# Expert stage of a token-routed layer: first-layer weights copied by SBUF transfers on SP's queue in place of DVE, second inversion a tile later, expert numbers of the second round loaded three a tile

## The edit

The copy of a tile's weights into `w1` leaves DVE and becomes a transfer from SBUF to SBUF that SP issues, with the same two buffers and the same condition for a free one, and PE waits for the transfer. SP therefore loads the expert numbers too: 19 when the first sorting is done, 15 ahead of tile 19. SP's loads of the weights of experts 6 and 7 now stand in the same queue, after the copies of tiles 12 and 14. `invert(1)` on PE and `route_out(1)` on DVE move from tile 11 to tile 12. PE, ACT and DVE load the second round's 15 expert numbers as three in each of tiles 14 to 18, in place of all 15 at tile 18.

```diff
--- before.py
+++ after.py
@@ -258,7 +258,7 @@
         s_above, s_cnt = sem("s_above"), sem("s_cnt")
         s_rkx, s_rank = sem("s_rkx"), sem("s_rank")
 
-        s_w1 = sem("s_w1")
+        s_w1 = [sem("s_w1_0"), sem("s_w1_1")]
         s_XT, s_xhi, s_xlo = sem("s_XT"), sem("s_xhi"), sem("s_xlo")
         s_H = [sem("s_H0"), sem("s_H1")]
         s_g = [sem("s_g0"), sem("s_g1")]
@@ -333,8 +333,22 @@
 
             each_step(body)
             sp.dma_start(wide(b2_sb[:, :, :]), b2.broadcast_to([P, 2 * E * D])).then_inc(s_b2, 16)
-            for x in range(E, 2 * E):
-                load_first(x)
+            load_first(E)
+            load_first(E + 1)
+
+            found = {}
+            sp.wait_ge(s_esplit, 2 * E)
+            sp.wait_ge(s_route, 1)
+            lookup(mybir.EngineType.SP, found, 0, TC)
+            for t in range(TT):
+                if t == TC:
+                    sp.wait_ge(s_esplit, 4 * E)
+                    sp.wait_ge(s_route, 2)
+                    lookup(mybir.EngineType.SP, found, TC, TU)
+                upto(sp, s_H[1], t - 1)
+                sp.dma_start(w1[:, t % 2, :], wide(e_w[:, ds(found[t], 1), 0:W1])).then_inc(s_w1[t % 2], 16)
+                if t in (12, 14):
+                    load_first(E + 2 + (t - 12) // 2)
 
 
         @block.gpsimd
@@ -581,9 +595,9 @@
             expert_hi(0)
             for t in range(TT):
                 par = t % 2
-                if t == TC - 1:
+                if TC - 5 <= t < TC:
                     act_e.wait_ge(s_route, 2)
-                    lookup(mybir.EngineType.Activation, found, TC, TU)
+                    lookup(mybir.EngineType.Activation, found, TC + 3 * (t - TC + 5), 3)
                 if t + 1 < TT:
                     expert_hi(t + 1)
                 if t in at_tile:
@@ -903,11 +917,6 @@
                 own(dve.tensor_copy(rkx[:, NT, :], n_over[:, :]))
                 dve.tensor_tensor(rkx[:, 0:NT, :], same[:, :, :], oh_r[:, :, 0, :], ALU.mult).then_inc(s_rkx, 1)
 
-            def copy_w1(t):
-
-                upto(dve, s_H[1], t - 1)
-                dve.tensor_copy(w1[:, t % 2, :], wide(e_w[:, ds(found[t], 1), 0:W1])).then_inc(s_w1, 1)
-
             def rows_lo(t):
 
                 dve.wait_ge(s_xhi, t + 1)
@@ -930,18 +939,16 @@
             found = {}
             dve.wait_ge(s_route, 1)
             lookup(mybir.EngineType.DVE, found, 0, TC)
-            copy_w1(0)
             own(dve.tensor_tensor(keys[:, :, :], oh_r[:, :, 0, :], spread(common, NT), ALU.mult))
             rows_lo(0)
             for t in range(TT + 2):
-                if t == TC - 1:
+                if TC - 5 <= t < TC:
                     dve.wait_ge(s_route, 2)
-                    lookup(mybir.EngineType.DVE, found, TC, TU)
+                    lookup(mybir.EngineType.DVE, found, TC + 3 * (t - TC + 5), 3)
                 if 0 <= t - 2:
                     rows_out(t - 2)
                 if t + 1 < TT:
                     rows_lo(t + 1)
-                    copy_w1(t + 1)
                 if t in at_tile:
                     piece_lo(at_tile[t])
                 if t <= LEVELS:
@@ -954,7 +961,7 @@
                     route_tiles(1)
                 if t == LEVELS + 3:
                     route_one_hots(1)
-                if t == LEVELS + 4:
+                if t == LEVELS + 5:
                     route_out(1)
 
 
@@ -1139,9 +1146,9 @@
             rows_t(0)
             for t in range(TT + 1):
                 par = t % 2
-                if t == TC - 1:
+                if TC - 5 <= t < TC:
                     pe.wait_ge(s_route, 2)
-                    lookup(mybir.EngineType.PE, found, TC, TU)
+                    lookup(mybir.EngineType.PE, found, TC + 3 * (t - TC + 5), 3)
                 if t + 1 < TT:
                     rows_t(t + 1)
                 if 1 <= t <= LEVELS:
@@ -1156,13 +1163,13 @@
                 if t == LEVELS + 2:
                     pe.wait_ge(s_ohx, 2)
                     counts(ohx, s_pre)
-                if t == LEVELS + 4:
+                if t == LEVELS + 5:
                     invert(1)
                 if t < TT:
                     x0h, x1h = xg_hi[:, par, 0:P], xg_hi[:, par, P:DX]
                     x0l, x1l = xg_lo[:, par, 0:P], xg_lo[:, par, P:DX]
                     pe.wait_ge(s_xlo, t + 1)
-                    pe.wait_ge(s_w1, t + 1)
+                    pe.wait_ge(s_w1[par], 16 * (t // 2 + 1))
                     for half in range(2):
                         upto(pe, s_g[half], t - 1)
                         for f in range(3 * half, 3 * half + 3):
```

## The computation

```python
def _expert_mix(h, route, W1, b1, W2, b2, n_exp):
    out = jnp.zeros_like(h)
    for e in range(n_exp):
        m = (route == e).astype(h.dtype)[:, None]
        out = out + m * (jax.nn.gelu(h @ W1[e] + b1[e], approximate=False) @ W2[e] + b2[e])
    return out

capacity = N // 4
pc = softmax(h @ Wsc + bsc);  route_c = argmax(pc)
dropped = rank of a token among those of its expert, by falling pmax_c, >= capacity
common = _expert_mix(h, route_c, W1c, b1c, W2c, b2c, 4) * scale_c
pu = softmax(h @ Wsu + bsu);  route_u = argmax(pu)
unique = _expert_mix(h, route_u, W1u, b1u, W2u, b2u, 4) * scale_u
out = common + dropped[:, None] * unique
```

## Baseline

| what | value |
|---|---|
| time, median of 3 runs | 357.62 us (356.26 to 357.71) |
| profiled execution: its time / its span | 356.36 us / 354.6 us |
| first matmul of an expert tile's first layer | 198.48 us from the span's start |
| PE busy, 215 to 235 us / 235 to 255 us / 295 to 315 us | 20.00 of 20.00 / 17.35 of 20.00 / 20.00 of 20.00 us |
| DVE busy in the same stretches | 15.25 / 17.14 / 8.92 us |
| granted TensorE clock in the same stretches | 1.00 / 1.00 / 1.00 |
| DMA engines' busy share in the same stretches | 0.34 / 0.38 / 0.42 |
| weight copy on DVE (L909) | 34 times, 25.6 us, mean 754 ns |
| transfers of SP's queue over the span | 17.29 MB, 14.9% of 16 engines |
| indirect transfers of POOL's queue over the span | 8.28 MB, 12.6% of 16 engines |

### Its profile

The page is one execution under the profiler, slowest core; times in us unless marked ns, Lnnn a source line. Parts: engine busy times, 40 slices in busy tenths (PEclk is TensorE's granted clock), DMA queues, the critical chain, the costliest instruction groups (busy, mean ns, idle before and its releaser), DMA issues.

```text
span 354.6 us, 9981 instructions
## 1 busy us (share of the span) xinstructions
PE 285.0 (80%) x3518; PEld 262.8 (74%) x3518; DVE 218.1 (62%) x613; ACT 193.7 (55%) x584; POOL 232.6 (66%) x303
## 2 busy tenths in 40 slices
PE   0019998999989999998520799997999899999960
PEld 0018787988878888886310699996999799999950
DVE  4667889487858787654366577779766333443410
ACT  1415887678768787777120344455577354555410
POOL 6379999999999998523701625667566566666340
PEclk9999999899989999999955599999999999999995
DMA  6806013313121303031170313232563213441000
GB/s 104 322 13 236 12 36 113 99 35 106 39 94 41 106 28 94 27 97 53 63 272 1 105 25 57 51 53 40 135 151 65 42 38 54 61 62 25 2 0 0
DMA packets 16128, 26.21 MB, mean 74 GB/s; under 512 B 4400, under 2 KB 12304, under 8 KB 16080
## 3 DMA queue, kind: packets, MB, share of 16 engines
q1 hardware_dynamic: 8784, 17.29, 14.9%
q0 software_dynamic: 7296, 8.28, 12.6%
HBM read 19.65 MB, written 7.01 MB: 75 GB/s over the span
## 4 chain that ended last, share of the span: by engine, by line
PE 51%; POOL 27%; DVE 8%; issue 5%; DMA 4%; ACT 2%; SPq 1%; POOLq 0%; DVEq 0%; ACTq 0%
PE bank L973 19%; PE bank L1179 18%; POOL xn L390 10%; POOL rstd L384 4%; POOL h L358 4%; DMA stage<-in_wqkvp 3%; POOL h L377 2%; PE bank L998 2%; PE bank L967 2%; POOL vare L382 2%; POOL base L365 2%; PE bank L1015 2%; POOL base L368 2%; PE bank L1048 2%; PE bank L968 2%
## 5 line engine op out<-in xcount | busy, mean ns | idle before, releaser
L466 POOL DMA_INDIRECT out<-y,idx_out x34 | 55.9, 1645 | 51.5 <-DVE y L927 49.9
L1179 PE MATMUL bank<-e,stage 128*128 x408 | 73.8, 331 | 0.8 <-DVE yb L923 0.8
L595 ACT ACTIVATE stage<-bank,b_sb 128x128 f32<-128x128 f32 x204 | 56.8, 367 | 25.9 <-PE bank L973 25.9
L1179 PEld LDWEIGHTS bank<-e,stage 128*128 128x128 f32 x408 | 65.5, 191 | 1.0 <-issue 1.0
L973 PE MATMUL bank<-xg_hi,w 128*128 128x128 f16 x612 | 62.2, 222 | 0.0
L973 PE MATMUL bank<-xg_lo,w 128*128 128x128 f16 x408 | 60.2, 222 | 0.0
L517 ACT ACTIVATE probs<-bank,negmax 128x128 f32<-128x128 f32 x192 | 55.3, 389 | 0.2 <-DVE negmax L674 0.2
L390 POOL TENSOR_SCALAR xn<-h,mv,rstd 128x192 f32<-128x192 f32 x64 | 52.8, 830 | 2.4 <-POOL rstd L384 1.8
L973 PEld LDWEIGHTS bank<-xg_hi,w 128*128 128x128 f16 x612 | 53.0, 99 | 0.4
L454 POOL DMA_INDIRECT xg<-xrows,idx_in x34 | 35.8, 1054 | 26.6 <-DVE idx_in L865 16.5
L923 DVE TENSOR_TENSOR yb<-bank,b_sb 128x192 f32<-128x192 f32 x34 | 12.2, 358 | 52.9 <-PE bank L1179 48.2
(11 more groups left out here) (200 smaller groups left out, 666.0 us busy)
## 6 DMA issues: line engine op xcount, KB each, us to landing
w_f<-in_wexp SPq DMA_DIRECT2D x8, 768.0 KB, 6.9
e<-in_wexp SPq DMA_DIRECT2D x8, 576.0 KB, 4.2
xrows<-xn SPq DMA_DIRECT2D x16, 128.0 KB, 1.7
out<-h SPq DMA_DIRECT2D x16, 96.0 KB, 1.7
stage<-in_wqkvp SPq DMA_DIRECT2D x2, 576.0 KB, 8.3
b_sb<-in_b SPq DMA_DIRECT2D x1, 768.0 KB, 4.5
xg<-xrows,idx_in POOLq DMA_INDIRECT x34, 2.9
out<-y,idx_out POOLq DMA_INDIRECT x34, 3.5
```

What stands on the lines that cost most here:

```text
L466: pool.indirect_dma_start(out=out, out_offset=bass.IndirectOffsetOnAxis(ap=idx_out[:, o:o + 1], axis=0), in_=y[:, o % YB, :], in_offset=No ...
L595: ins = act_e.activation(act[:, par, f * P:(f + 1) * P], bank[:, 2 * par + half, (f % 3) * P:(f % 3 + 1) * P], ACT.Gelu, bias=b1_sb[:, ds( ...
L1179: ins = pe.matmul(to, act[:, 1 - par, c * P:(c + 1) * P], wide(e_2[:, ds(found[o], 1), c * D:(c + 1) * D]), start=(c == 0), stop=(c == FC ...
```

## Measured

Change in run time: +0.85%.

The changed kernel took 360.25 us in the median of 10 runs (358.18 to 361.84), beside 356.95 us of the kernel before (10 runs, 355.56 to 358.88). The ratio is 1.0085, with a 95% interval of 1.0053 to 1.0117: slower by 0.85%, clear of the noise. The profiled execution has a span of 359.0 us, 4.4 us more than before.

A forecast was written before the change was run, and what follows sets the result against it. PE was taken to bound the expert stage, at 3.9 us a late tile. The terms -2.65 - 1.0 + 0.8 + 1.0 were summed to about -1.9 us, giving 355.6 us, range 353.5 to 359.5 us.

The forecast's parts named there:

- the two loads make tiles 13 and 15 late by about 0.5 us each: On SP's queue, 768 KB loads (6.9 us) ahead of the copies for tiles 13 and 15: 1.0 us lost together.
- DVE is off PE's path, so its 25.6 us of copies are worth nothing by themselves: Expert stage: DVE loses 34 copies of about 0.75 us, off the path of busy PE, so no gain by themselves.
- the later inversion and DVE's fewer copies together give back the 2.65 us: Before the second inversion PE waits 2.65 us for DVE's one-hots; a tile later, all of it counted as gained.
- 1.0 us gained by the expert numbers: PE's 1.65 us standstill loading 15 numbers: three a tile cost about 0.3 us, partly hidden, so 1.0 us gained.
- 0.8 us lost at the first tile: First copy not hidden: weights land near 199.3 us where PE began at 198.5 us, so 0.8 us lost.
- The rival of the forecast: Copies meet gathers and scatters, land in about 6.5 us; each tile pair stretches 0.4 us, about 362 us; slower given 0.22.

## Afterwards

### Why the prediction was wrong

The change moved the copy of each tile's first-layer weights from DVE to transfers that SP issues, put the second inversion a tile later, and loaded the second round's expert numbers three a tile. The forecast was 1.9 us faster, 355.6 us; it came out 0.85% slower, 360.25 us beside 356.95 us.

**The main cause.** SP issues in program order. Between the copies of tiles 12 and 13 stands the load of expert 6's weights (768 KB), and SP stood there until DVE had freed the load buffer at 249.55 us. So the copy of tile 13 left at 250.05 us, 2.0 us after its own buffer was free, 0.5 us behind the load, and landed 8.9 us later. PE stood 4.17 us for it, and then ran that tile at a granted clock near half for another 2.9 us: 7.1 us in the profiled execution, more than all that the change gave (2.70 us up to tile 12 and 1.84 us up to tile 18). With the same loads in buffers of their own, so that SP had nothing to wait for and the order in the queue stayed, the kernel took 353.85 us, 0.9919 of before (0.9891 to 0.9946); with the loads issued one copy later it took 354.3 us, 0.9927 (0.9903 to 0.9951).

**The step that failed: "the two loads make tiles 13 and 15 late by about 0.5 us each".** The forecast gives no working for the 0.5 us, and nothing in it prices the wait of the engine that issues both. Taken as 0.5 us, the term for tile 13 measured 4.17 us of standing and 2.9 us of slow clock; that for tile 15 measured nothing, because PE's own delay gave its copy 5.4 us behind the load. What would have shown it beforehand is the wait condition inside the load, a buffer last read by DVE's piece in tile 11, read against the time at which tile 11's first layer ends.

**The clock was not in the sum.** A wait of 4.2 us cost 7.1 us, since the tile behind it ran at the level of 1.2 GHz (0.55 granted in that stretch, 1.00 before and after). The Trainium skill's page "TensorE: Matmul & The Clock Gate", section "Part 1: The HAM clock gate", says that the throttled clock is the default and activity releases it; this trace agrees, with the lower level right after the standstill. The kernel before had waits of 2.65 and 1.65 us in the same stage and its first layers behind them took the usual 1.68 us.

**Right on balance, wrong for two copies: DVE is off PE's path, so its 25.6 us of copies are worth nothing by themselves.** With only the transfers in place, and the loads out of their way, the kernel took 357.79 us, 1.0003 of before (0.9972 to 1.0034). But two of the 34 copies, 0.67 us each, stood in the chain of waits of the kernel before, on the way to the second inversion. With the copies off DVE and the inversion in its old place PE waited 1.36 us there in place of 2.65 us; about as much was lost again to slower gathers at the first tile and to a wait of 0.66 us at tile 16.

**Right: the later inversion and DVE's fewer copies together give back the 2.65 us.** From the first tile to tile 12 the changed kernel gains 2.70 us. The later place alone, with DVE still copying, gained 1.32 us over the same tiles, as a new wait of 1.4 us for DVE came up. **Too small: 1.0 us gained by the expert numbers.** All of PE's 1.65 us went, with no idle time left in the chain. Three numbers took 0.77 us to load and not the 0.3 us of the forecast, but PE's matmuls ran on beside it, tile after tile at 3.90 us. With these two parts and no transfers the kernel took 353.37 us, 0.9905 of before (0.9871 to 0.9939).

**Right in size by luck: 0.8 us lost at the first tile.** It started 0.72 us late. PE did not wait there for the weights but for the rows of tile 1: beside the first two copies its gather landed at 198.7 us in place of 198.0 us.

**Left out: SP's own loading of 15 numbers.** SP's load of them took 3.16 us, from 279.8 us on, behind a wait for DVE's last piece of weights. So the copy of tile 19, whose buffer was free at 279.24 us, left at 283.11 us, and PE waited 0.93 us for it.

**A slip in the sum.** The terms add up to 1.85 us less, which from the 357.62 us known then is 355.8 us and not 355.6 us; nothing hangs on it.

**The rival of the forecast, copies of 6.5 us that stretch every pair of tiles, did not happen.** The copies landed in 3.6 us in the median, against 6.1 us that a tile leaves, and PE runs from tile 20 to the end with no wait for weights.

### What to carry to other kernels

Before regular transfers are put on a queue that already carries others, read the waits of the others: an engine issues in order, so one `wait_ge` for a free buffer holds back everything behind it and then releases it in a bunch. Give such a transfer a buffer that is free early, or put it behind the copy that is needed first. Moving work off an engine gives time only where another engine waits for it: here two copies of 34 were such, 1.3 us of 25.6 us. And a short standstill of TensorE can cost more than its length when the clock falls with it.

### What the runs showed of the hardware

A copy of 576 KB from SBUF to SBUF (128 rows of 4,608 bytes) landed in 3.0 us at the least and 3.6 us in the median, while a load of the same size from HBM took 4.2 us. POOL's gathers beside these copies landed in 4.0 us in place of 2.9 us. In the run with the loads a copy later the DMA engines moved 293 to 323 GB/s at a share of 0.94 to 1.01 from tile 12 to tile 15, and PE did not wait there.

How late a copy came behind a load of 768 KB went with the lead of the load: 0.5 us behind it on the same queue a copy landed in 8.9 us, 3.4 us behind it in 4.3 and 4.9 us. The lead alone does not settle it: a third copy, also 3.4 us behind a load, let PE begin only 6.7 us after its issue.

One load of 15 run-time numbers took 3.71 us on PE and 3.47 us on DVE in the kernel before, and 3.16 us on SP in the changed one. A load of three took 0.70 to 0.79 us, and the earlier load of 19, before the expert stage, 1.80 to 2.05 us. No run here shows why the 15 took longer than the 19.
